# Attention stage: statistics and ranges of a group taken one group later, two pairs of slots for the exponentials, VectorE's small work behind both products

## What was changed

The exponentials get two pairs of slots: even slots b use the old place in `Bm`, odd slots a new one in `A`, and `weights_exp(b, half)` waits for the product of slot b-2. `x_stats(g-2)` moves from between the products of the slot with b % 4 == 0 to behind both products of the slot with b % 4 == 3, three slots later. The ranges move from one place behind the slot with b % 4 == 1 of group g to two places, one each behind the slots with b % 4 == 0 and 1, of the group g-3, so three slots or four slots later. `divisors` moves from between the products to behind both. Two ranges of group 5 come behind the loop.

```diff
-        decay = Bm[:, 8704:9728].rearrange("p (s c) -> p s c", s=2)
+        decay = [t.rearrange("p (s c) -> p s c", s=2) for t in (Bm[:, 8704:9728], A[:, 13312:14336])]
...
             def weights_exp(b, half):
                 act.wait_ge(S["ld_ready"], 2 * b + half + 1)
-                if b >= 1:
-                    act.wait_ge(S["prod_done"], 2 * b + half - 1)
-                act.activation(decay[:, half, :], bank(half), ACT.Exp).then_inc(S["exp_done"], 1)
+                if b >= 2:
+                    act.wait_ge(S["prod_done"], 2 * b + half - 3)
+                act.activation(decay[b % 2][:, half, :], bank(half), ACT.Exp).then_inc(S["exp_done"], 1)
...
-                                  decay[:, half, :].rearrange("p (j c) -> p j c", j=2),
+                                  decay[b % 2][:, half, :].rearrange("p (j c) -> p j c", j=2),
...
-                if b % 4 == 2 and g >= 1:
-                    divisors(g - 1)
-                if b % 4 == 0 and g >= 2:
-                    x_stats(g - 2)
                 weights_of(b, 1)
                 if b == 0:
                     ts(wqb, wtmp, MAGIC, None, ALU.subtract).then_inc(S["wq_ready"], 1)
+                if b % 4 == 0 and g >= 3:
+                    x_range(g - 3, 0)
+                if b % 4 == 1 and g >= 3:
+                    x_range(g - 3, 1)
+                if b % 4 == 2 and g >= 1:
+                    divisors(g - 1)
                 if b % 4 == 3 and g >= 1:
                     mean_squares(g - 1)
-                if b % 4 == 1 and g >= 2:
-                    x_range(g - 2, 0)
-                    x_range(g - 2, 1)
+                if b % 4 == 3 and g >= 2:
+                    x_stats(g - 2)
...
             mean_squares(m)
+            x_range(m - 2, 0)
+            x_range(m - 2, 1)
             x_stats(m - 1)
```

## The computation

```python
log_d = lf[..., 1:, None] - lf[..., None, 1:] + i_pre[..., None, :]   # masked, causal
m = jnp.max(log_d, axis=-1, keepdims=True)
d_mat = jnp.exp(log_d - m)
scores = jnp.einsum('bhtd,bhsd->bhts', q, k) * (1.0 / np.sqrt(DH))
s_mat = scores * d_mat
denom = jnp.maximum(jnp.abs(jnp.sum(s_mat, -1, keepdims=True)), jnp.exp(-m)) + BACKEND_EPS
h = jnp.einsum('bhts,bhsd->bhtd', s_mat, v) / denom
...
h = h * rsqrt(mean(h * h) + NORM_EPS) * gain          # per head
```

## The kernel as it stood

| | |
|---|---|
| median of 3 runs | 978.51 us (978.12 to 979.17) |
| the profiled execution: its time | 976.88 us |
| its span, first to last instruction | 975.0 us |
| mean granted TensorE clock | 0.809 of 2.4 GHz |
| busy: PE | 635.8 us (65%) |
| busy: DVE | 670.6 us (69%) |
| busy: ACT | 430.7 us (44%) |
| busy: POOL | 205.5 us (21%) |
| moved by DMA | 13.13 MB |

### Its profile

How to read it: one execution, slowest core, us unless ns; L and a number is a source line. 1 busy time by engine, 2 the same in 40 slices (tenths; PEclk the granted TensorE clock), 3 DMA queues, 4 the chain that set the end, 5 groups by cost and what they waited for, 6 DMA issues and landing times.

```text
span 975.0 us, 16673 instructions
## 1 busy us (share of the span) xinstructions
PE 635.8 (65%) x5953; PEld 445.9 (46%) x6037; DVE 670.6 (69%) x1893; ACT 430.7 (44%) x890; POOL 205.5 (21%) x165
## 2 busy tenths in 40 slices
PE   4948666666225269100007037999999999999998
PEld 4933222222111247000007037677765676777776
DVE  7576333333579894789997988465665777888775
ACT  2325223222287615543346132556554545454453
POOL 3000333333314450012210002677600000000000
PEclk9999877777755559655557565899999999999999
DMA  7000000000000100000004000000000000001000
GB/s 181 22 1 1 1 1 1 1 1 1 1 1 1 34 10 1 1 9 11 0 21 133 0 0 1 1 2 1 1 2 2 12 1 12 11 0 33 0 12 12
DMA packets 20748, 13.13 MB, mean 13 GB/s; under 512 B 1580, under 2 KB 19240, under 8 KB 20680
## 3 DMA queue, kind: packets, MB, share of 16 engines
q1 hardware_dynamic: 20680, 12.27, 4.6%
HBM read 9.12 MB, written 2.10 MB: 12 GB/s over the span
## 4 chain that ended last, share of the span: by engine, by line
PE 39%; DVE 27%; issue 4%; ACT 3%; POOL 1%; SPq 0%; DVEq 0%; DMA 0%; ACTq 0%; POOLq 0%
PE PS L1485 7%; PE PS L1500 6%; PE PS L1502 6%; PE PS L1501 6%; PE PS L1486 6%; DVE Bm L1069 5%; DVE rowm L1081 5%; PE PS L1484 4%; DVE A L1064 4%; DVE hmm L1006 2%; DVE hmm L1007 2%; DVE A L723 2%; DVE xn_w L723 1%; PE PS L1518 1%; ACT A L624 1%
## 5 line engine op out<-in xcount | busy, mean ns | idle before, releaser
L686 ACT ACTIVATE A<-PS,small_t 128x512 f32<-128x512 f32 x256 | 168.7, 688 | 125.7 <-PE PS L1486 124.2
L1500 PE MATMUL PS<-kT_w,A 128*128 128x128 bf16 x1024 | 174.9, 219 | 0.9 <-DVE A L1175 0.9
L1501 PE MATMUL PS<-kT_w,A 128*128 128x128 bf16 x1024 | 174.8, 219 | 0.0
L1502 PE MATMUL PS<-kT_w,A 128*128 128x128 bf16 x1024 | 174.8, 219 | 0.0
L1175 DVE TENSOR_TENSOR A<-A 128x512 bf16<-128x512 f32 x192 | 123.5, 689 | 12.0 <-ACT A L686 10.8
L1500 PEld LDWEIGHTS PS<-kT_w,A 128*128 128x128 bf16 x1024 | 100.2, 98 | 12.7 <-issue 4.8
L1501 PEld LDWEIGHTS PS<-kT_w,A 128*128 128x128 bf16 x1024 | 100.2, 98 | 6.5
L1437 PE MATMUL PS<-identf,slab 128*128 128x128 f32 x128 | 20.0, 309 | 125.2 <-ACT xn_w L653 121.8
L1485 PE MATMUL PS<-A,xn_w 128*128 128x512 bf16 (+1 forms) x256 | 98.5, 385 | 3.6 <-issue 0.4
L1502 PEld LDWEIGHTS PS<-kT_w,A 128*128 128x128 bf16 x1024 | 100.2, 98 | 0.0
L1486 PE MATMUL PS<-A,xn_w 128*128 128x512 bf16 (+1 forms) x256 | 98.3, 384 | 0.0
(11 more groups left out here) (286 smaller groups left out, 1347.9 us busy)
## 6 DMA issues: line engine op xcount, KB each, us to landing
slab<-in_L_ffn_w_dram SPq DMA_DIRECT2D x16, 256.0 KB, 3.1
xs<-in_x_dram SPq DMA_DIRECT2D x4, 512.0 KB, 5.9
cs<-in_ctx_dram SPq DMA_DIRECT2D x4, 512.0 KB, 6.6
out_dram<-xs SPq DMA_DIRECT2D x8, 256.0 KB, 2.3
A<-Bm SPq DMA_DIRECT2D x9, 64.0 KB, 2.0
xn_w<-in_L_ffn_W_dram SPq DMA_DIRECT2D x2, 256.0 KB, 2.7
A<-Bm SPq DMA_DIRECT2D x4, 36.0 KB, 1.9
A<-Bm SPq DMA_DIRECT2D x4, 24.0 KB, 1.8
```

What stands on the lines that cost most here:

```text
L686: act.activation(hf[:, e % 2, c, :], bank(c), ACT.Gelu_apprx_tanh, bias=b1).then_inc(S["h_gelu"], 1)
L1500: pe.matmul(o, hh[:, e % 2, c, t], w2h[:, e, c, :], start=(c == 0 and k == 0), stop=False, skip_group_check=True)
L1501: pe.matmul(o, hh[:, e % 2, c, t], w2l[:, e, c, :], start=False, stop=False, skip_group_check=True)
L1502: ins = pe.matmul(o, hl[:, e % 2, c, t], w2h[:, e, c, :], start=False, stop=(c == NC - 1), skip_group_check=True)
```

## Forecast, written ahead of the run

VectorE's six waits for GpSimd's chain (54.5 us) came first, then a 3.26 us slot loop. Cutting 142.15 to 78.24 us saves 63.9, other terms 0: 978.51 becomes 914.6 us, range 910 to 923.

## Measured

The kernel now needs 6.6% less time.

The changed kernel takes **913.92 us** (median of 4 runs, 913.1 to 915.11), against 978.78 us for the kernel before, measured beside it: a ratio of 0.9339 with a 95% interval of 0.9323 to 0.9355. The forecast was 914.6 us. The profiled execution took 913.36 us with a span of 911.6 us, 63.4 us less than before.

What follows compares the result with a forecast made beforehand.

Steps and rivals of the forecast that it cites:

- The sum: Whole kernel: 24 attention slots fall from 142.15 to 78.24 us, saving 63.9; 978.51 us becomes 914.6; chance 0.82.
- The split of the 63.9 us: Attention loop: 54.5 us waits for GpSimd, 4.7 statistics, 4.7 clock and restart (0.8 for each wait).
- Small work at 0: Behind both products: ranges, divisors and statistics fit 1.88 us of slack per slot; b % 4 == 3 keeps 0.30; cost 0.
- Two pairs at 0: ScalarE's exponentials: a second pair of slots buys nothing, 0 out of at most 1.7 us of waits.
- The tail at 0: Behind the loop: group 5's statistics (0.79 us) and ranges (1.27 us) fall into existing waits; cost 0.
- GpSimd beside VectorE: Attention loop: GpSimd's chain now overlapping VectorE's work could slow it by up to 8 us; taken as 0.
- (b): Attention loop: GpSimd slowed, its chain exceeds four slots and the wait returns; 21 us more, 936 us; chance 0.03.
- (c): Attention loop: TensorE's clock falls without pauses, 28 us more over 24 slots, 943 us; chance 0.02.
- (d): Attention loop: GpSimd and VectorE exclude one another; kernel slower, 986 us with 12 us added per group; chance 0.02.
- (e): Statistics: they move but still wait for a semaphore of the same group, leaving today's 978 us; chance 0.01.
- (a): Attention loop: b % 4 == 3 overruns its 0.30 us or GpSimd slows VectorE; up to 8 us more, 915 to 923; chance 0.10.

Runs made afterwards that it cites:

- the first experiment: The changed kernel with one pair of slots and the divisors between the products again, only statistics and ranges later: 918.46 us, ratio 0.9394.

## Review

### Why the prediction was right

**The sum** held. Its one large term, 142.15 us to 24 x 3.26, came out at 78.24 us, the predicted 78.24. That the waits end once the chain of 9.8 us has four slots is shown by the run with the statistics two slots behind, where the first wait came back with the predicted 4.2 us and the loop lost 19.2 us, though not in the shares expected. The clock, assumed at 1.00, was 1.00. The forecast is 0.7 us above the median; the profiled executions differ by 63.4 us. That it lies so near is in part luck: 1.8 us more ahead of the loop and 1.3 us less behind it, of which the sum had neither, nearly cancel.

**The split of the 63.9 us** beside the sum was wrong, and the total doesn't rest on it. Waits and statistics (54.5 + 4.7) took the place of the 0.99 us that VectorE idles ahead of product (b, 1) in any slot. A slot with a wait was 12.11 us long (153.90 to 166.01; the first of the six 12.22), 8.85 more than 3.26, so over six waits the two cost 53.2 us. Clock and restart were then the other 10.7 us, 1.8 for each wait and not 0.8: the first slot behind a wait took 4.40 us and the second 3.46 to 4.10.

**Small work at 0** held, with the room mis-sized to the safe side: 2.06 us of room, not 1.88, and behind L911 the next instruction starts after 0.11 us, not 0.26 (136.17 to 136.28), so b % 4 == 3 keeps 1.05 - 0.60 = 0.45 us, not 0.30.

**Two pairs at 0** held in three comparisons. One clause beside it was wrong: that the pair makes the late product (b+1, 0) harmless. It is harmless with one pair too; it ends at 137.73 in the rows above, and the exponential that would overwrite its slot starts only at 138.23, when ScalarE is done with the slot before.

**The tail at 0** held: the last L916 starts 11.33 us behind product (31, 1), before 11.32.

**GpSimd beside VectorE** was taken at 0 and is 0 on the loop, but the contention is real. The prediction bounded the hold of the divisors by the rest of L425 and left it to the slack; it is 0.8 to 0.9 us each time, covered behind both products. Had the divisors stayed between them, it would have cost 4.5 us by the medians and 6.1 us on the loop: this is what the move of the divisors is worth, not a wider gap. That was not foreseen, and the expectation of the first experiment (914 us) failed by it.

Of the rivals, (b), (c), (d) and (e) did not come true, and of (a) only this covered part.

### What to carry to other kernels

Measure a wait from its cause: the chain's length against the time between its start and its reader says how far the reader must move, and a move short of that leaves the difference. Before pricing a second buffer, find the loop that sets the period. Here it ran over a copy that stood between two exponentials, and swapping two lines of its queue brought more than every other small part.

When work of two engines that used to alternate is made to overlap, look at the instructions of the one that fall into the other's.

### What the runs showed of the hardware

A VectorE instruction with two SBUF operands that came due while GpSimd ran a 128x512 float32 multiplication or addition (L424, L425) stood until that GpSimd instruction ended: L901, L902 and L905 (128x32) took 0.8 to 1.3 us in the place of 0.2, by how much of GpSimd's was left, and ended within 0.1 us of it, in every such case of the traces. Where the two start together it can go the other way: in the first experiment L901 at 129.08 took 0.20 us and L424, from 129.07, took 1.35 instead of 1.26. Behind the loop of the run with the statistics two slots behind, the second of two powers took 3.13 us instead of 2.91; L959, with two SBUF operands, was running (210.25 to 210.93) when it started.

Not held were the ranges, with one operand in SBUF (0.68 us at 124.16, beside L424 from 123.64, in the run with `keep` behind both exponentials and the divisors one slot earlier), and the products (0.69 us, the other operand in PSUM). One SBUF tensor is not enough to be free of it, though: in the next stage four L723 (128x128 of `xs`) took 1.88 us beside GpSimd's L437, where four without it took 1.11, in the changed kernel as in the one before. GpSimd's power on 128x16, once it ran, held nothing: behind the loop the two-operand L901, in the rows below, runs beside it, and so does L959 (190.56, 0.69 us).

```profile
188.60 5.89 POOL L415 TENSOR_TENSOR slab<-slab,mhalf 128x16 f32<-128x16 f32 x2 [3.32 <-DVE slab L911]
```

```profile
189.98 0.21 DVE L901 SCALAR_TENSOR_TENSOR slab<-Bm 128x32 f32<-128x32 f32 x1 [0.67 <-ACT Bm L550]
```

The Trainium skill (GPSIMD Engine Reference, Key points) names contention with instructions of two SBUF inputs. The trace agrees for L424 and L425, where the hold lasted until GpSimd's instruction ended (120.27 against 120.19), and not for the power, beside which L901 took its usual 0.21 us.
